# Two attentions with projections in half jobs, and an earlier rounding in the feed-forward

**Profiler page.** How to read it: one execution, slowest core, us unless ns; L and a number is a source line. 1 busy time by engine, 2 the same in 40 slices (tenths; PEclk the granted TensorE clock), 3 DMA queues, 4 the chain that set the end, 5 groups by cost and what they waited for, 6 DMA issues and landing times. The chain is left out here.

```text
span 3911.5 us, 59522 instructions
## 1 busy us (share of the span) xinstructions
PE 3321.3 (85%) x16554; PEld 1774.6 (45%) x16554; DVE 2585.4 (66%) x5778; ACT 2054.3 (53%) x2985; POOL 979.5 (25%) x1116
## 2 busy tenths in 40 slices
PE   3889898888888899998588888888888877799999
PEld 1344444444443576676233333333333333566766
DVE  5456555555553899997366656566666663799997
ACT  2344444444443333332288878888888887233333
POOL 3345444445441222222110110011101100122222
PEclk9789888899897899999688989798899996899999
DMA  3454544544541111111533333333333330111111
GB/s 111 114 139 128 148 124 124 148 124 131 143 112 55 37 47 46 43 48 50 171 100 91 100 87 105 98 87 105 107 91 100 93 100 25 41 47 42 48 46 40
DMA packets 257677, 351.13 MB, mean 90 GB/s; under 512 B 25808, under 2 KB 148560, under 8 KB 257616
## 3 DMA queue, kind: packets, MB, share of 16 engines
q1 hardware_dynamic: 247376, 333.61, 30.3%
q10 hardware_dynamic: 10240, 16.79, 1.7%
HBM read 180.43 MB, written 150.99 MB: 85 GB/s over the span
## 5 line engine op out<-in xcount | busy, mean ns | idle before, releaser
L652 DVE CUSTOM_DVE_ANT_0 b_s_ps<-b_s_ps,b_table 128x512 f32<-128x512 f32 x1024 | 690.2, 716 | 401.2 <-PE b_s_ps L913 383.7
L646 DVE TENSOR_REDUCE a_top<-a_s_ps 128x2 f32<-128x256 f32 (+3 forms) x512 | 422.5, 825 | 341.7 <-PE a_s_ps L922 338.8
L784 ACT ACTIVATE a_probs<-a_st_ps 128x1024 f32<-128x1024 f32 (+3 forms) x512 | 348.2, 700 | 479.2 <-PE a_st_ps L943 457.3
L784 ACT ACTIVATE b_probs<-b_st_ps 128x1024 f32<-128x1024 f32 x512 | 519.7, 1015 | 152.0 <-PE b_st_ps L943 150.4
L773 ACT ACTIVATE b_st_ps<-b_table 128x1024 f32<-128x1024 f32 x512 | 526.3, 1028 | 14.3
L913 PE MATMUL b_s_ps<-b_k_stack,b_q_stack 48*128 48x512 f32 x1024 | 258.9, 502 | 221.4 <-DVE b_top L652 207.9
L1375 PE MATMUL f_down<-wd_t,f_h_t 128*128 128x256 f32 x1536 | 356.3, 382 | 5.9 <-DVE f_x_out L1249 4.2
L1352 PE MATMUL f_gate<-wgu_t,f_z_t 128*128 128x352 f32 x1024 | 350.5, 465 | 3.0 <-ACT f_z_t L1295 3.0
L1145 POOL TENSOR_TENSOR f_h_dq<-f_h_q,f_h_scale 128x704 f32<-128x704 f32 x128 | 177.7, 1388 | 688.4 <-DVE f_h_q L1223 688.4
L1356 PE MATMUL f_up<-wgu_t,f_z_t 128*128 128x352 f32 x1024 | 348.5, 463 | 0.0
L960 PE MATMUL b_o_ps<-b_probs,b_values 128*32 128x512 f32 x2048 | 333.6, 730 | 0.0
(11 more groups left out here) (170 smaller groups left out, 5166.5 us busy)
## 6 DMA issues: line engine op xcount, KB each, us to landing
qk_rows<-a_parts SPq DMA_DIRECT2D x192, 256.0 KB
qk_rows<-b_parts SPq DMA_DIRECT2D x192, 256.0 KB
a_q_stack<-qk_rows SPq DMA_DIRECT2D x128, 192.0 KB
a_k_stack<-qk_rows SPq DMA_DIRECT2D x128, 192.0 KB
b_q_stack<-qk_rows SPq DMA_DIRECT2D x128, 192.0 KB, 3.9
b_k_stack<-qk_rows SPq DMA_DIRECT2D x128, 192.0 KB, 3.9
a_swapped<-a_plain ACTq DMA_DIRECT2D x128, 128.0 KB, 3.8
a_x_in<-in_x SPq DMA_DIRECT2D x16, 512.0 KB, 6.4
```

The source lines that it names most:

```text
L646: dve.tensor_reduce(out=top[:, g, :].rearrange("p (f c) -> p f c", f=2)[:, :, col], in_=s_ps[:, :, 0:keys_of(qt)], op=ALU.max, axis=AX.X)\
L652: ins = dve.tensor_tensor_reduce(out=s_ps[:, f, :], in0=s_ps[:, f, :], in1=table[:, HT * t + 2 * hp + f, P * qt:P * qt + L], scale=1.0, sc ...
L784: act.activation(probs[:, ko % 2, 2 * pr:2 * pr + 2, first:L], st_ps[s % 2][:, :, first:L], ACT.Exp, scale=SCALE if rotary else 1.0).then_ ...
```

**Timings so far.**

| | us |
|---|---|
| median of three runs | 3928.29 |
| lowest, highest | 3906.46, 3947.19 |
| profiled execution, its own time | 3913.23 |
| span of the profiled execution | 3911.5 |

**Task.**

```python
x = x + attn_a(layernorm(x))   # layernorm inside too, 16 heads of 16, rope, causal softmax
x = x + ffn(layernorm(x))      # fp4(silu(fp4(z) @ Wg.T) * (fp4(z) @ Wu.T)) @ Wd.T, hidden 704
x = x + attn_b(layernorm(x))   # 16 heads of 16, softmax(q k / 4 + bias[head, i - j])
x = x + ffn(layernorm(x))
```

**Modification.** In both attentions a q or k projection becomes two jobs of 256 columns, and value and output projections become four jobs of one tile each instead of two of two. The list of jobs is laid out anew: projections stand in even steps, transpositions in odd ones; q and k of heads 8 to 15 come 8 steps earlier, the output projection later. ScalarE copies the turned maxima to SBUF and makes the high part from that copy, and VectorE the low part; misc counts as emptied after the first copy. Values are kept in a buffer of their own and GpSimd places both halves. The second attention gets its own z. The DMA queue's order follows. In the feed-forward, VectorE makes z's difference and its scaling right behind z's sum, ahead of h's sum.

```diff
-COS_LAG, ROPE_LAG, ADD_LAG = 3, 4, 5
+COS_LAG, ROPE_LAG, ADD_LAG = 2, 4, 5
...
-LATE_TICK = 3
+FIRST_TICK, LATE_TICK = 19, 3
...
+LHALF = L // 2
-JOBS = ((1, "turn_max", (0, 1), 0),
+JOBS = ((0, "item", (1, 1), 1),
+        (1, "turn_max", (0, 1), 0),
+        (2, "item", (2, 0), 1),
         (3, "turn_o", (1, 1), -1),
-        (4, "turn_heads", 0, -1),
-        (5, "turn_heads", 1, -1),
-        (7, "out", 0, -1),
+        (4, "item", (2, 1), 1),
+        (5, "turn_heads", 0, -1),
+        (6, "item", (3, 0), 1),
+        (8, "item", (3, 1), 1),
         (9, "turn_max", (1, 0), 0),
+        (10, "value", 0, 1),
         (11, "turn_o", (0, 0), 0),
-        (12, "item", 2, 1),
-        (14, "out", 1, -1),
-        (16, "item", 3, 1),
-        (18, "turn_max", (1, 1), 0),
+        (12, "value", 1, 1),
+        (13, "turn_heads", 1, -1),
+        (14, "value", 2, 1),
+        (16, "value", 3, 1),
+        (17, "turn_max", (1, 1), 0),
+        (18, "out", 0, -1),
         (19, "turn_o", (0, 1), 0),
-        (20, "value", 0, 1),
-        (21, "value", 1, 1),
-        (22, "turn_z", 0, 2),
+        (20, "out", 1, -1),
+        (21, "turn_z", 0, 2),
+        (22, "out", 2, -1),
         (23, "turn_z", 1, 2),
+        (24, "out", 3, -1),
         (25, "turn_max", (0, 0), 1),
-        (26, "item", 0, 2),
+        (26, "item", (0, 0), 2),
         (27, "turn_o", (1, 0), 0),
-        (30, "item", 1, 2))
+        (28, "item", (0, 1), 2),
+        (30, "item", (1, 0), 2))
...
-        z, res = (sb("z", [P, NT, D]), sb("res", [P, NT, D])) if rotary else (x_res, x_in)
+        z, res = sb("z", [P, NT, D]), sb("res", [P, NT, D]) if rotary else x_in
...
-        late_values = sb("late_values", [P, NT, HT, DH])
+        next_values = sb("next_values", [P, NT, H, DH])
...
+            def place_first_values(p):
+
+                since(pool, pv_done, at(p, 16, -8))
+                pool.wait_ge(v_ready, at(p, NT, NT))
+                pool.sem_inc(pool_gate, 1)
+                pool.tensor_copy(values[:, :, 0:HT, 0:DH], next_values[:, :, 0:HT, :]).then_inc(first_ready, 1)
...
             def max_low(p, t, g):
                 dve.wait_ge(m_high, at(p, 4, 2 * t + g + 1))
-                dve.scalar_tensor_tensor(out=m_parts[:, 1, :], in0=misc[0:2 * HT, 0:P], scalar=-1.0,
-                                         in1=m_parts[:, 0, :].bitcast(FP32), op0=ALU.mult, op1=ALU.subtract)\
+                dve.tensor_tensor(m_parts[:, 1, :], m_turn[:, :], m_parts[:, 0, :].bitcast(FP32), ALU.subtract)\
                     .then_inc(m_low, 1)
...
-            def add_bias(p, i):
+            def add_bias(p, i, h):
 
                 kind, t = "qk"[i % 2], i // 2
-                act.wait_ge(proj_done, at(p, NI, i + 1))
-                if rotary:
+                act.wait_ge(proj_done, at(p, 2 * NI, 2 * i + h + 1))
+                if h == 0 and rotary:
                     since(act, cos_done, at(p, NI, i))
                     since(act, item_swapped, at(p, 32 * NI, 32 * i))
-                else:
+                if h == 0 and not rotary:
                     since(act, low_done, at(p, NI, i))
-                out, scale = (plain if rotary else qk)[:, :], 1.0
+                out, scale = (plain if rotary else qk)[:, LHALF * h:LHALF * (h + 1)], 1.0
...
             def max_high(p, t, g):
+                n = at(p, 4, 2 * t + g)
+                since(act, m_low, n)
+                act.wait_ge(m_turned, at(p, 4, 2 * t + g + 1))
+                act.activation(m_turn[:, :], misc[0:2 * HT, 0:P], ACT.Copy, scale=-1.0).then_inc(m_copied, 1)
+                act.wait_ge(m_copied, at(p, 4, 2 * t + g + 1))
                 since(act, m_loaded[t if g else 1 - t][1 - g], at(p, 64, 64 if t or g else 0))
-                act.wait_ge(m_turned, at(p, 4, 2 * t + g + 1))
-                act.activation(m_parts[:, 0, :], misc[0:2 * HT, 0:P], ACT.Copy, scale=-1.0).then_inc(m_high, 1)
+                act.activation(m_parts[:, 0, :], m_turn[:, :], ACT.Copy).then_inc(m_high, 1)
...
-            def project(p, i):
+            def project(p, i, h):
 
                 kind, t = "qk"[i % 2], i // 2
                 pe.wait_ge(zt_copied, at(p, DT, DT))
                 for j in range(DT):
-                    ins = pe.matmul(misc[:, :], weight[kind][:, j, t * P:(t + 1) * P], zt[:, j, :],
+                    ins = pe.matmul(misc[:, 0:LHALF], weight[kind][:, j, t * P:(t + 1) * P],
+                                    zt[:, j, LHALF * h:LHALF * (h + 1)], start=(j == 0), stop=(j == DT - 1))
+                ins.then_inc(proj_done, 1)
...
-                return {"turn_max": lambda: (m_low, at(p, 4, 2 * args[0] + args[1] + 1)),
+                return {"turn_max": lambda: (m_copied, at(p, 4, 2 * args[0] + args[1] + 1)),
...
                 if c == 0 and has(t, 0, 2 * (pairs - 2)):
                     z_add(i + 1)
+                    z_round(i + 1)
                 if c == 1 and has(t, 1, 2 * (pairs - 3) + 1):
                     z_norm_stats(i + 2)
                 if has(t, 0, NTOK - 1):
                     h_add(t)
-                if c == 0 and has(t, 0, 2 * (pairs - 2)):
-                    z_round(i + 1)
```

More of the change, by code:

```diff
@@ L257, in attention @@
         values = sb("values", [P, NT, H, VW])
-        late_values = sb("late_values", [P, NT, HT, DH])
+        next_values = sb("next_values", [P, NT, H, DH])
         top = sb("top", [P, 2, 2 * HT])
+        m_turn = sb("m_turn", [2 * HT, P])
         m_parts = sb("m_parts", [2 * HT, 2, P], F32R)
@@ L276, in attention @@
         zt_done, zt_copied, proj_done = sem("zt_done"), sem("zt_copied"), sem("proj_done")
-        item_biased, item_swapped, cos_done, sin_done = (
-            sem(n) if rotary else None for n in ("item_biased", "item_swapped", "cos_done", "sin_done"))
-        qk_ready, high_done, low_done = sem("qk_ready"), sem("high_done"), sem("low_done")
+        item_copied, high_done, low_done = sem("item_copied"), sem("high_done"), sem("low_done")
+        item_swapped, cos_done, sin_done, qk_ready = (
+            sem(n) if rotary else None for n in ("item_swapped", "cos_done", "sin_done", "qk_ready"))
         parts_saved = [sem(f"parts_saved{i}") for i in range(2)]
@@ L282, in attention @@
         m_loaded = [[sem(f"m_loaded{t}{g}") for g in range(2)] for t in range(DT)]
-        v_proj, v_ready, late_ready = sem("v_proj"), sem("v_ready"), sem("late_ready")
+        v_proj, v_ready = sem("v_proj"), sem("v_ready")
+        first_ready, late_ready = sem("first_ready"), sem("late_ready")
         s_done, max_done = sem("s_done"), sem("max_done")
-        m_turned, m_high, m_low = sem("m_turned"), sem("m_high"), sem("m_low")
+        m_turned, m_copied, m_high, m_low = sem("m_turned"), sem("m_copied"), sem("m_high"), sem("m_low")
         st_done, exp_done, pv_done = sem("st_done"), sem("exp_done"), sem("pv_done")
@@ L302, in attention @@
         x_dst_v = x_dst.rearrange("b (t p) d -> b p t d", p=P)
-        item_copied = item_biased if rotary else qk_ready
         n_set = 9 if rotary else 6
@@ L352, in item_steps @@
             for tick, kind, args, off in JOBS:
-                if kind == "item" and tick + lag in (s, s + TICKS):
+                if kind == "item" and args[1] == 1 and tick + lag in (s, s + TICKS):
                     p = b + off if tick + lag == s else b - 1 + off
                     if ok(p):
-                        found.append((p, args))
+                        found.append((p, args[0]))
             return found
@@ L438, in body @@
                     sp.sem_inc(dma_gate, 1)
-                    if not rotary:
-                        sp.wait_ge(zt_copied, min(b + 2, B) * DT if isinstance(b, int) else at(b, DT, 2 * DT))
-                        sp.sem_inc(dma_gate, 1)
                     sp.dma_start(x_res[:, :, :], x_dst_v[b - 1, :, :, :]).then_inc(res_loaded, 16)
@@ L452, in body @@
                     load_max(b, 1, 0)
[L453 to L456, removed]
                 if ok(b + 1):
+                    save_item(b + 1, 2)
+                    save_item(b + 1, 3)
                     load_stack(b + 1, 0, 1, at(b, TICKS, 16))
@@ L461, in body @@
                 if ok(b + 1):
-                    save_item(b + 1, 2)
-                    save_item(b + 1, 3)
                     load_stack(b + 1, 1, 0, at(b, TICKS, 24))
@@ L467, in body @@
                     load_table(3)
+                if ok(b - 1):
+                    sp.wait_ge(out_added, at(b - 1, NT, NT))
+                    sp.sem_inc(dma_gate, 1)
+                    sp.dma_start(x_dst_v[b - 1, :, :, :], x_res[:, :, :]).then_inc(x_stored, 16)
+                if ok(b + 1):
+                    load_max(b + 1, 0, 0)
                 if ok(b + 2):
@@ L471, in body @@
                     sp.dma_start(x_dst_v[b + 2, :, :, :], res[:, :, :]).then_inc(res_saved, 16)
-                if ok(b + 1):
-                    load_max(b + 1, 0, 0)
             bodies(sp, body)
@@ L507, in rotate_cosine @@
             def rotate_cosine(p, i):
```

(90 more changed lines are left out.)

**Effect.** New time over old: 0.9569, so faster.

| | us |
|---|---|
| the kernel before, median of four runs | 3921.55 |
| changed kernel, median of four runs | 3755.37 (3744.17 to 3764.68) |
| ratio, 95% interval | 0.9569 (0.9509 to 0.9628) |
| profiled execution, its own time and span | 3744.17, 3742.4 |

The account below looks back on a forecast made before the run. No single engine is full; engines hold each other up through the PSUM bank misc and TensorE's fixed order. Second attention 70, first attention 55 and feed-forward 10 us off make 135, giving 3795 us, range 3715 to 3905.

Parts of the forecast that it names:

- an even load of the steps: Second attention: whole projections hold back next step's scores; half jobs in steps without a weighing should keep steps even; unpriced separately.
- The second attention's 70 us: Second attention: net 70 us off, from 95 us of waits removed less about 22 us of added ScalarE copying.
- the share of the waits that goes: Second attention: 165 us of named waits in 1200 make 190 in about 1400; half taken, 95 us off.
- ScalarE's added copies: Second attention: 64 maxima copies of 0.25 us more, half copies at 0.40 us each; about 22 us more for 16 batches.
- The copied maxima: Attentions: freeing misc after ScalarE's first copy takes VectorE out of the chain before score matmuls; no separate gain given.
- The first attention's 55 us: First attention: half jobs fill TensorE's gaps before score matmuls; just under half of 120 idle us in the stage, 55 off.
- The feed-forward's 10 us: Feed-forward: VectorE's 0.25 us wait for h's bowl per pair, 16 us over 64 pairs, partly given back; 10 us off.
- The granted clock: TensorE's clock of 0.88 in the first attention may rise, as it is 1.00 where TensorE is 95% busy; left unpriced.
- The strongest other side: First half copies stall ScalarE and delay exponentials: 0.4 us in 512 places, ending near 3985 us; over 1% slower 0.10.

**Why the prediction was right, and where its terms were off.**

**The main cause.** The prediction said faster, by 135 us to 3795, in a range of 3715 to 3905; measured were 166 us, 3755. TensorE has a fixed order, and the change closes the gaps in it from two sides at once. Half projections in the steps without a weighing of values fill the light steps: TensorE's wait for VectorE's maxima in the second attention went from 165.8 us in 1200 to 20.6 in 1100. Copying the turned maxima at once out of misc, the one bank that all jobs write, lets the job of the next step begin. The new list needs the copy: with the bank held until VectorE had made the low part of the maxima, everything else changed, the kernel took 3907 us, not clearly less than before. TensorE's wait for the maxima was down there too (25.4 us in 1200), but it waited 100.5 us in 1200 for the low part. With the copy alone, in the old list, the kernel took 3854, and the wait for the maxima stayed at 163.4. So the copy gains 70 us by itself, the list with its halves and the feed-forward 15, and together they gain 166.

**That an even load of the steps matters**, the prediction's first argument, was right, and it takes both the length of the jobs and their place. With the whole list one step later, so that the half jobs stand behind the weighings, the kernel took 3897 us and the wait for the maxima in the second attention was back at 144.4 us in 1200. With whole jobs in the new list it took 4027, more than before. This depends on the stage: in the profiled executions, one step later cost the second attention 144 us and the first 17, while whole jobs cost the first 188 and the second 92.

**The second attention's 70 us were too small: 109 were measured.** The term that was mis-sized is the share of the waits that goes, put at one half without a row for it. ScalarE's waits for turned scores and projections fell not by half but from 169 us in 1200 (129.3 and 39.8) to 26 in 1100 (23.8 and 2.6). As both stretches hold 446 exponentials, they can be set against each other: 143 us of these waits went, a new wait for a DMA took back 30, and ScalarE's busy time rose by 15 (1012.16 to 1027.18), which explains 98 of the 100 us. What worked in the other direction:

- ScalarE's added copies were put at 22 us. By their durations they are more: a half copy took 0.458 us, not 0.40, and the two copies of the maxima 0.249 and 0.308, so 64 x (2 x 0.458 - 0.689) + 64 x 0.307 is 34 us. But ScalarE's busy time rose by only 15 us in the stretch, some 17 in the stage (an estimate, 512 exponentials for 446), as the records of consecutive instructions overlap: one that starts at 2060.89 and lasts 0.63 us ends at 2061.52, and the next starts at 2061.42. So this term was not too small. The Trainium skill, in "ScalarE: Activation LUTs", section "What ACT_TABLE_LOAD costs", gives 280 ns and 0.833 ns for each column for an activation with a bias in memory; by it a half copy takes an estimated 0.493 us and a whole one 0.707, and the traces agree within 8% (0.458 and 0.689).
- ScalarE waits 30.0 us in 1100 until a DMA has saved earlier parts, which cost it nothing before; the prediction had no term for it. This wait stood in every run with the new list (36.9, 31.8 and 20.1 us in 1100, with whole jobs, one step later and with the bank held) and not with the copy alone in the old list, so it comes with the list and its DMA order. That q and k of heads 8 to 15 now come 8 steps earlier is the likely reason, not tried.
- TensorE stands 39.0 us in 1100 in front of a half projection behind the copy of turned heads, which stands in ScalarE's order behind that DMA wait: in one such place the DMA wait of 2.40 us ends at 2060.89 and TensorE goes on at 2063.00 after 3.30. Part of the gain is so given back; no run tried to get it.

**The copied maxima were named without a price.** The prediction said only that VectorE leaves the chain. This was the largest missing term: 70 us alone and 151 with the rest. TensorE's wait for the low part before the change (25.1 and 9.7 us in 1200 of the second attention) could not show the 151, as the new list puts a half job closer behind each transposition of maxima.

**The first attention's 55 us came out as 46, which is near in part by luck.** Half jobs do fill the gaps before the score matmuls, as the prediction said: TensorE's idle time there went from 54.1 us in 1000 to 3.5 in 900. But with the bank held the new list made this stage 27 us longer, as TensorE then waited 82 us in 900 for the low part instead of 21, and the copy alone, which had no price, gained 31. In the steady part of the changed kernel 58 us were won (from the first transposition of maxima to the last, 1131.5 us before and 1073.7 after). But the first transposition comes 10 us later and the end behind the last one is 2 us longer: two half jobs of k and three of the four value jobs, the third behind a wait of 6.20 us for VectorE, now stand between the preparation of the weights and the first plain scores (at 93.4 instead of 79.0 us). The prediction left the start out.

**The feed-forward's 10 us were 15**: z's steps fill VectorE's wait of 0.25 us in each pair, and a pair takes 17.18 us instead of 17.38. Both stages together took 1148 to 1150 us in every run with this reordering and 1162 to 1163 without it, whatever the attentions did.

**The granted clock** was left to the range, and it rose: from 0.88 to 0.92 and from 0.89 to 0.93 in the two attentions' windows. It does not simply follow TensorE's idle time, though: with the list one step later TensorE was idle 95.5 of 900 us in the first attention, much as before the change (94.1), at a granted clock of 0.94 against 0.89. With whole jobs in the new list it was 0.83 there, where a projection took 1.99 us ahead of a wait of 1.78 and 3.48 behind it. In the changed kernel a half job takes 1.13 us at a granted clock of 1.00 and, at the one place shown here, 2.08 at 0.50 behind a wait of 3.15 us (behind the wait of 3.30 us named above it took 1.13, so such a wait does not always slow what follows):

```profile
1976.31 1.13 PE L865 MATMUL b_misc<-b_zt,b_w_q 128*128 128x256 f32 x4
...
1983.79 2.08 PE L865 MATMUL b_misc<-b_zt,b_w_k 128*128 128x256 f32 x4 [3.15 <-ACT b_heads_t L806]
```

The Trainium skill, in "TensorE: Matmul & The Clock Gate", section "What's actually happening", has only the two levels of 1.2 and 2.4 GHz; the two durations of one job, 1.13 and 2.08 us, agree with that. Over the same 446 exponentials of the second attention TensorE's idle time fell by 71 us (218 to 147) and its busy time by 29 (982 to 953), though its matmul instructions became more (4742 to 4930). How much of the 166 us is the clock and how much the waits themselves was not separated by a run.

**The strongest other side** was a stall of ScalarE, whose first half copy waits for the previous item's swap and cosine two steps sooner. Its price does not add up: 0.4 us in each of 512 places is 205 us, and beside the forecast gain that ends at 4000 us, not 3985. The stall is there: 34.5 us for the swap and 26.2 for the cosine in 900 us of the first attention, where neither was among ScalarE's larger waits before. But ScalarE is busy 435 of 900 us in that stage, and its waits for the projections fell from 112.7 to 33.5 us. So the stage became faster all the same; the stall by itself was not tried.

**What to carry to other kernels.**

Where several engines meet once in each step and one has a fixed order, look at what each step holds: a light step makes that engine wait and a full one makes the others wait, and cutting big jobs to the size of the gap and placing them in the light steps took most of both away here (166 us of TensorE's waits to 21, 169 of ScalarE's to 26). A bank that all jobs share is then passed on in almost every step, so its release should hang on one short copy: hung on a chain over ScalarE and VectorE, it cost this list nearly all of its gain. Price such parts together: undone singly, whole jobs cost 271 us, one step's shift 141 and the late release 151, out of 166 in all, so the parts do not add up.

**What the runs showed of the hardware that was not expected.**

Halving a projection cost TensorE little: 1.13 us for a half job against 1.99 for a whole one, both at a granted clock of 1.00, so two halves take 0.27 us more, while ScalarE's half copy costs two thirds of a whole one (0.458 against 0.689 us). And on VectorE a step that needs the result of the one before it starts a little after that one's end: z's difference 0.04 us (3516.87 behind 3516.83) and z's scaling 0.11 us (3517.67 behind 3517.56). Steps that do not need it overlap with it by 0.08 us: z's sum starts at 3516.15 before an end at 3516.23, h's sum at 3518.28 before one at 3518.36.
